# The norms' rows turned by whole-array transpositions in place of identity products on two column tiles

### Which function is being tuned?

```python
def _ln(x, g, b, eps=1e-05):
    m = jnp.mean(x, axis=-1, keepdims=True)
    v = jnp.mean(jnp.square(x - m), axis=-1, keepdims=True)
    return (x - m) / jnp.sqrt(v + eps) * g + b
...
def step(t, p):          # six layers; H = 16 heads of D = 64; FF = 512
    skv, sq, sow, sob, ckv, cq, cow, cob, w1, b1, w2, b2, pg, pb = p
    tn = _ln(t, norm_g, norm_b)
    t = _mha(tn, tn, skv, sq, sow, sob, tgt_mask) + t
    tn = _ln(t, norm_g, norm_b)
    t = _mha(src, tn, ckv, cq, cow, cob, src_mask) + t
    tn = _ln(t, pg, pb)
    t = t + (jax.nn.relu(tn @ w1 + b1) @ w2 + b2)
    return (t, None)
```

### What does the change do?

In `turn`, the two products of 64 columns of z with the identity are replaced by one transposition of the whole z. The semaphore, the bank, and the place of the turn in the order stay the same. The serving function `halves` is still used by the other products.

```diff
                     def turn(st, k, bank, users, name):
 
                         need(st.z_done, k)
                         free(users, name)
-                        last = halves(bank[:, 0:S], st.z[:, :], ident[:, :])
+                        last = nc.tensor.transpose(bank[:, 0:S], st.z[:, :], ident[:, :])
                         last.then_inc(st.turned, 1)
```

### What did one profiled run look like?

How to read it: one execution, slowest core, us unless ns; L and a number is a source line. 1 busy time by engine, 2 the same in 40 slices (tenths; PEclk the granted TensorE clock), 3 DMA queues, 4 the chain that set the end, 5 groups by cost and what they waited for, 6 DMA issues and landing times.

```text
span 2164.5 us, 94659 instructions
## 1 busy us (share of the span) xinstructions
PE 2102.2 (97%) x31012; PEld 1793.0 (83%) x31012; DVE 1745.5 (81%) x8710; ACT 1773.9 (82%) x7347; POOL 1436.0 (66%) x2632
## 2 busy tenths in 40 slices
PE   7779999999999999999999999999999999999987
PEld 5658888888888888888888888888888888888865
DVE  3648888888888888888888888888888888888864
ACT  2259888888888888888888888888888888888863
POOL 1246776776767767777677677777776776777743
PEclk9989999999999999999999999999999999999999
DMA  7534444545444445444554444455444454444432
GB/s 175 127 89 109 108 99 98 136 118 127 98 106 107 127 121 126 98 104 100 131 129 119 103 105 99 119 133 123 107 97 106 119 133 117 109 98 107 97 87 51
DMA packets 279547, 241.33 MB, mean 111 GB/s; under 512 B 45020, under 2 KB 271428, under 8 KB 279492
## 3 DMA queue, kind: packets, MB, share of 16 engines
q1 hardware_dynamic: 279412, 240.18, 46.4%
q10 hardware_dynamic: 80, 0.49, 0.1%
HBM read 31.89 MB, written 1.05 MB: 15 GB/s over the span
## 4 chain that ended last, share of the span: by engine, by line
PE 91%; issue 1%; ACT 1%; POOL 1%; DVE 0%; SPq 0%; DMA 0%; POOLq 0%; DVEq 0%; ACTq 0%
PE bank L1097 57%; PE bank L1153 17%; PE bank L1187 8%; PE bank L1177 8%; ACT L_c_probs L1475 1%; ACT L_probs L1475 0%; POOL L_probs L1667 0%; PE bank L1248 0%; PE bank L1276 0%; PE bank L1216 0%; PE bank L1220 0%; SPq L1008 0%; PE bank L1238 0%; PE bank L1267 0%; DMA L_pT<-L_blocks 0%
## 5 line engine op out<-in xcount | busy, mean ns | idle before, releaser
L1475 ACT ACTIVATE L_probs<-L_masked,L_least 128x128 f32<-128x128 f32 x1536 | 592.9, 391 | 5.5 <-DVE L_least L1784 5.5
L1475 ACT ACTIVATE L_c_probs<-L_c_masked,L_c_least 128x120 f32<-128x120 f32 x1536 | 582.7, 387 | 0.0
L1667 POOL TENSOR_TENSOR L_c_probs<-L_c_probs,L_c_part 128x480 f32<-128x480 f32 x384 | 378.0, 995 | 234.5 <-DVE L_c_part L1803 234.5
L1667 POOL TENSOR_TENSOR L_probs<-L_probs,L_part 128x512 f32<-128x512 f32 x384 | 391.8, 1042 | 99.8 <-DVE L_part L1803 99.7
L1784 DVE CUSTOM_DVE_ANT_0 L_masked<-bank,L_sa_mask_now 128x128 f32<-128x128 f32 x1536 | 342.3, 284 | 14.9 <-issue 12.8
L1784 DVE CUSTOM_DVE_ANT_0 L_c_masked<-bank,L_ca_mask_now 128x120 f32<-128x120 f32 x1536 | 329.3, 275 | 8.6 <-ACT L_c_probs L1475 4.0
L1475 ACT ACTIVATION_READ_ACCUMULATOR L_c_probs<-L_c_masked,L_c_least 128x1 f32 x1536 | 295.2, 192 | 0.0
L1475 ACT ACTIVATION_READ_ACCUMULATOR L_probs<-L_masked,L_least 128x1 f32 x1536 | 292.9, 191 | 0.0
L1862 DVE STREAM_TRANSPOSE L_blocks<-L_probs 128x1024 f32<-128x1024 f32 x192 | 238.7, 1243 | 8.4 <-POOL L_probs L1667 6.8
L1862 DVE STREAM_TRANSPOSE L_c_blocks<-L_c_probs 128x1024 f32<-128x1024 f32 x192 | 233.9, 1218 | 0.8 <-POOL L_c_probs L1667 0.8
L1153 PE MATMUL bank<-L_kT,L_qT 64*128 64x128 f32 x3072 | 223.1, 285 | 3.0 <-DVE L_least L1784 3.0
(11 more groups left out here) (174 smaller groups left out, 4307.5 us busy)
## 6 DMA issues: line engine op xcount, KB each, us to landing
L_pT<-L_blocks SPq DMA_DIRECT2D x768, 128.0 KB, 2.7
L_c_pT<-L_c_blocks SPq DMA_DIRECT2D x768, 128.0 KB, 2.7
comb_q<-in_caqT SPq DMA_DIRECT2D x6, 512.0 KB, 3.9
comb_o<-in_L_xattn_ca_ow SPq DMA_DIRECT2D x6, 512.0 KB, 5.6
L_cq<-L_cq_all SPq DMA_DIRECT2D x12, 256.0 KB, 2.8
L_sa_wo<-in_L_xattn_sa_ow SPq DMA_DIRECT2D x6, 512.0 KB, 3.7
L_co<-L_co_all SPq DMA_DIRECT2D x6, 512.0 KB, 3.3
L_w<-in_L_xattn_ff_w SPq DMA_DIRECT2D x12, 256.0 KB, 2.8
```

Source lines behind the costliest of these rows:

```text
L1475: last = nc.scalar.activation(probs[g // 2][:, g % 2 * GH + j, :, 0:w], masked[g % 2][:, j, :].rearrange("q (b c) -> q b c", b=BLK), ACT.E ...
L1667: nc.gpsimd.tensor_tensor(these, these, over, ALU.mult).then_inc(ready[g], 1)
```

### How fast was the old version?

| | before |
|---|---|
| median of 3 runs, us | 2168.49 (2164.22 to 2169.14) |
| profiled execution, us | 2166.33 |
| its span, us | 2164.5 |
| mean granted TensorE clock | 0.994 |
| TensorE busy (products) | 2102.2 us, 97% of the span |
| TensorE weight loads | 1793.0 us, 83% |
| VectorE, ScalarE, GpSimd busy | 81%, 82%, 66% |
| chain of work that ended last | TensorE 91%, issue 1%, ScalarE 1%, GpSimd 1% |
| products on z of the three norms | 384 records each, 38.0, 37.5 and 37.5 us busy |
| idle of TensorE just before them | 13.6 us (self-attention norm), 3.7 us (feed-forward norm), 1.7 us (cross-attention norm) |

### What happened to the run time?

Run time went up by 2.4%.

The changed kernel takes 2219.8 us (median of 4 runs, 2216.4 to 2220.2) against 2166.35 us for the kernel before (4 runs, 2164.09 to 2169.14; the median of 2168.49 us that the prediction starts from is of the first three). The ratio is 1.0242 with a 95% interval of 1.0228 to 1.0256: it is slower, by 53 us. The span of its profiled execution is 2217.6 us against 2164.5 us.

What follows compares the result with a forecast made beforehand. TensorE was taken to bound the decoder stage. A turn at 0.11 + 0.15 + 0.13 = 0.39 us against 0.22 gave 288 x 0.17 = 49 us, taken as 46 after waits: 2168.5 + 46 = 2214 us, 8 in 10 between 2188 and 2230.

Steps and rivals of the forecast that it cites:

- TensorE is the bound and takes the cost nearly whole: Decoder stage: TensorE is busy 97% of the span, so time added at the 288 turns goes nearly whole into the end.
- the instruction itself is cheaper: At each turn, one whole-array transposition of 0.11 us replaces four column-tile records taking 0.22 us, saving 0.11 us.
- changing the tiling costs more than this saves: At each turn between column-tiled neighbours, tiling changes make it 0.39 us against 0.22, 0.17 us more.
- the two changes at 0.28 us a turn: Tiling changes at a turn: 0.10 us before and 0.05 after going in, 0.10 and some 0.03 coming out.
- The last term: First column-tiled record behind the turn: some 0.03 us added for it.
- waits that TensorE has anyway: On TensorE, a few microseconds of the added 49 us fall into existing waits, leaving 46 us.
- The low end of the range: Two changes at 0.10 us with nothing behind them: 0.31 us a turn, 26 us in all; range stated from 2188 us.
- The strongest way to the other side: TensorE overlaps the tiling change with running products; most turns save 0.11 us, 26 us gone, 2143 us; faster given 0.07.

### Why was the prediction right, and what it mis-sized?

The main cause of the outcome: each whole-array transposition stands between products on column tiles, so TensorE changes its tiling twice at each of the 288 turns. The two changes cost 0.30 us a turn (0.11 on the group ahead, 0.14 in the turn, 0.05 on the group behind), and the shorter instruction saves 0.11 us: 0.19 us a turn, 55 us in all. The kernel went from 2166.35 to 2219.8 us, ratio 1.0242 [1.0228, 1.0256].

- That TensorE is the bound and takes the cost nearly whole: right. TensorE was busy 97% of the span before and is after. A steady decoder pass took 20.58 us before (from one group of query projections at 1001.47 to the next pass's at 1022.05) and 21.16 us after (1001.10 to 1022.26). That is 0.58 us a pass, three times 0.19, and over 96 passes 56 us. The spans differ by 53.1 us. Of the rest, 2.4 us lie ahead of every changed instruction: the profiled execution of the changed kernel reached its first turn at 111.04 us, the other at 113.41.
- That the instruction itself is cheaper, one transposition of 0.11 us for four column-tile records that take 0.22 us together: right. With the transposition issued twice, the second one added 33 us, or 0.11 us a turn.
- That changing the tiling costs more than this saves: right. Before, the projection ahead of the self-attention norm's turn took 1.74 us, the turn 0.22 and the projection behind it 1.75; after, 1.85, 0.25 and 1.80. The sum is 0.19 us more a turn.
- The mis-sized terms: the prediction put the two changes at 0.28 us a turn, 0.10 + 0.05 going in and 0.10 + 0.03 coming out, and they cost 0.30. The group ahead pays 0.11 us. The last term, the first column-tiled records behind the turn, had no row behind it; it was taken as 0.03 us and is 0.05 (1.80 against 1.75 us). The trace of the kernel before had it: a group of 16 records on column tiles behind the row-tiled scores takes 0.92 us (1008.12 to 1009.04), and the same work behind column tiles 0.87 us (1009.26 to 1010.13). The net cost is therefore 0.19 us a turn and not 0.17, 6 us in all. The prediction also took off 3 us for waits that TensorE has anyway. Its waits at the turns hardly moved: for the self-attention norm's row 13.6 us before and after, for the feed-forward norm's 2.8 and 2.2 us, for the cross-attention norm's 0.8 and 0.8. So 46 us were forecast, 55 us come out of the rows, and 53 us were measured.
- The low end of the range: the prediction derived it from two changes at 0.10 us with nothing behind them, 26 us in all. That gives 2194 us; the 2188 us that it stated lie below its own sum.
- The strongest way to the other side was that the array would hide the change under running products, with one weight load brought ahead. It did not. Before, the turn's first weight load started 0.11 us ahead of its product; after, it starts 0.01 us ahead, and the weight loads pause for 0.17 us before it. The Trainium skill, "TensorEngine Tiling (Array Packing)", section Key Properties, says that changing the tiling mode, and not merely the tile, drains TensorE. The trace agrees as far as it shows: the first load of the new tiling starts 0.20 us after the last products of the old one have started, where before it was brought ahead. That the products of the old tiling have all ended by then is not shown, since their ends are modelled. How much of the 0.10 us on the group ahead is products running out, and how much is the weight load that no longer hides, was not separated.
- That it is not the transposition as such: with an ordinary whole-array product of two records in its place the kernel took still more, 2266.8 us. And with all projections on the whole array, the same edit of the turns (column tiles to transposition) made the kernel faster, from 2424.5 to 2297.0 us. The edit's sign is set by the tiling of its neighbours.
- The granted clock had no part: it was 0.994 before and 0.992 after over the whole execution, 1.00 in the steady pass of both.

### What carries over to other kernels?

On a TensorE-bound kernel, count the changes of tiling in its order of work, not only the records: an instruction that is cheaper by half was a loss because it stood alone between groups of another tiling. Read such a cost from starts, over the group ahead, the changed one and the group behind: of the net 0.19 us, 0.16 are booked on the neighbours. Look for a change of tiling that the kernel already has, as its groups show the price (here column tiles and the row-tiled scores).

Where a whole-array transposition is wanted, let it stand next to work that is on the whole array already, or put several into one visit: here a second one cost only 0.11 us. Moving the neighbours to the whole array for its sake did not pay here: the kernel took 2297.0 us against 2219.8, as the attended values stayed on column tiles and a pass then had 12 changes against 10. Gathering the three turns of a pass into one visit was not tried.

### What did the runs show of the hardware?

- Leaving one tiling for another costs about 0.10 us at the end of the old group. From column tiles to the whole array, the 32 records of the self-attention's output projection took 1.85 us against 1.74; from the whole array to column tiles, with all projections on the whole array, its 16 records took 1.98 us against 1.89. From column tiles to row tiles it is the same in the kernel before: the 16 records of a query projection took 0.97 us ahead of the scores (1005.17 to 1006.14) and 0.87 ahead of column tiles (1001.47 to 1002.34).

```profile
1001.47 1.04 PE L1097 MATMUL bank<-L_sa_tnT,L_wq 128*64 128x128 f32 x16
1002.34 1.03 PE L1187 MATMUL bank<-L_c_pT,L_ctx_vals 120*64 120x512 f32 x4
```

- The first step in the new tiling depends on what it is. It costs 0.05 us more for column-tiled products (the cross-attention's output projection took 1.80 against 1.75 us), about 0.05 for a transposition (its record lasts 0.33 instead of 0.27 us), but 0.10 us for whole-array products (the same projection as 16 whole-array records took 1.89 us behind column tiles and 1.79 behind the whole array). This goes with the turn as a whole-array product, which took 0.16 us more than the transposition though its second record accounts for only 0.11.
- A change of 2.4% in time does not show in TensorE's busy share: it is at 97% of the span in both. In the timeline a record's end lies behind the next one's start (the 32 records of the output projection run from 1018.36 for 1.92 us, and the turn starts at 1020.21), so a longer step from start to start counts as busy.
- The time up to the first turn differed between executions with the same 496 products ahead of it: 111.0, 111.4, 113.4, 115.5, 116.9 and 117.2 us in the profiled executions of the six kernels, at a mean granted clock of 0.94 to 0.98 in that stretch. So up to 6 us of a difference between two single executions can lie ahead of the change.
